# Layer 1's sums, router chain and fill moved between units; layer 0's first five scattered writes issued one step sooner

## The edit

Layer 1, full steps (s0 from 6): the multiply-adds go from units 4, 6, 9, 10 to 4, 5, 7, 8, the two partial sums from 5 and 8 to 6 and 9, the last sum from 13 to 12; the one-hot of ranks (hotr) goes from unit 7 to 11, its input's cast from 10 to 13; x1's statistics from 11 to 10; the router's normalised row (xr) from 9 to 8 on ScalarE, its transposes (XT) from 11 to 10 on TensorE, their copy from 12 to 11; the first bf16 part from 10 to 9; the gathers' pace ends at unit 9 in place of 11.

Layer 1, fill: gathers 5 to 7 of a step are issued at the start of the next one, ahead of the roots; the products and sums go to late units; x2's statistics come ahead of the units; in step 4 the normalised row, Q's projection and the parts go to units 14 and 15, and Q is made in psE[0].

Layer 0: the writes k = 0 to 4 are issued in stage "place", k = 5 to 7 in "post" of the next step; the row numbers are made at unit 5 in place of 8, once in place of twice.

```diff
-PACE = ((0, 2, 4, 6, 8, 10, 12, 14), (2, 3, 4, 5, 6, 8, 10, 11))
+PACE = ((6, 8, 10, 12, 14, 0, 2, 4), (2, 3, 4, 5, 6, 7, 8, 9))
+AT_ONCE = 5
+FULL = 6
 PRODUCTS = (0, 1, 2, 3)
-ADDED = (4, 6, 9, 10)
+ADDED, TWO, ONE, ALL = (4, 5, 7, 8), 6, 9, 12
+def units_of_sum(s0):
+    if s0 >= FULL:
+        return PRODUCTS, ADDED, TWO, ONE, ALL
+    if s0 == FULL - 1:
+        return (8, 9, 10, 11), (10, 11, 13, 14), 12, 13, 15
+    if s0 == FULL - 2:
+        return (12, 13, 14, 15), (15, 15, 15, 15), 15, 15, 15
+    return (8, 9, 10, 11), (15, 15, 15, 15), 15, 15, 15
+AHEAD_OF_ROOTS = 5
...
                 def scatter(k, unit):
-                    if not st.on("post"):
+                    stage = "place" if k < AT_ONCE else "post"
+                    if not st.on(stage):
...
-                    for k in (0, 1, 2, 3):
+                    for k in (5, 6, 7):
                         scatter(k, PACE[L][k])
+                    scatter(0, PACE[L][0])
                     rotated()
-                    for k in (4, 5):
+                    for k in (1, 2):
                         scatter(k, PACE[L][k])
                     remainder()
-                    scatter(6, PACE[L][6])
+                    scatter(3, PACE[L][3])
                     third_part()
-                    scatter(7, PACE[L][7])
-                elif st.on("attn"):
-                    for k in range(K):
-                        gather(k, PACE[L][k])
+                    scatter(4, PACE[L][4])
+                else:
+                    if 0 < st.s0 < FULL:
+                        for k in range(AHEAD_OF_ROOTS, K):
+                            gather(Step(1, st.s0 - 1), k, 0)
+                    if st.s0 >= FULL - 1:
+                        for k in range(K):
+                            gather(st, k, PACE[L][k])
                     remainder()
                     third_part()
-                else:
-                    remainder()
-                    third_part()
-                    for k in range(K):
-                        gather(k, PACE[L][k])
+                    if st.s0 < FULL - 1:
+                        for k in range(AHEAD_OF_ROOTS):
+                            gather(st, k, 0)
...
-                    if u == (10, 12)[L] and st.on("route"):
+                    if u == (10, 11)[L] and st.on("route"):
...
-                    if u == (6, 9)[L] and st.on("route"):
+                    if u == (6, 8)[L] and st.on("route"):
...
-                    if u == 11 - L and st.on("front"):
+                    if u == (15 if filled else (11, 9)[L]) and st.on("front"):
...
-                    if u == 8 and st.on("place") and L == 0:
+                    if u == 5 and st.on("place") and L == 0:
...
-                    if u == 7 and st.on("post") and L == 1:
+                    if u == 11 and st.on("post") and L == 1:
                         v_.tensor_tensor(hotr[:, :, :], over_k(iota_r), over_e(rankf[:, 0, :], P), ALU.is_equal)\
...
-                    if u == 13 - 2 * L and st.on("back"):
+                    if u == 13 - 3 * L and st.on("back"):
...
-                    if u == 10 + L and st.on("route"):
+                    if u == 10 and st.on("route"):
                         b = st.buf("route")
                         product("XT", "route", [(s_xr, st.n("route"))],
...
+                    if u == 15 and st.on("front") and L == 1 and st.s0 == FULL - 2:
+                        q_rows(st)
```

More of the change, by code:

```diff
@@ L144, in before @@
                 i, s = i + len(names), s - 1
+            if (self.L, s, names[i]) == (1, FULL - 2, "Q"):
+                continue
             if 0 <= s - LAG[MISC[self.L][i][1]] < PAIRS and s >= 0:
@@ L688, in scatter, with gather @@
                 def scatter(k, unit):
-                    if not st.on("post"):
+                    stage = "place" if k < AT_ONCE else "post"
+                    if not st.on(stage):
                         return
-                    b = st.buf("post")
+                    b = st.buf(stage)
                     if k == 0:
-                        hold(pool, s_posi, st.n1("post"))
-                        if st.s0 == LAG["post"] + PAIRS - 1:
+                        hold(pool, s_posi, st.n1(stage))
+                        if st.s0 == LAG[stage] + PAIRS - 1:
                             pool.wait_ge(d_zero, 16 * CLEARS)
-                    else:
-                        paced(unit)
-                    g.indirect_dma_start(xs_d[:, :], bass.IndirectOffsetOnAxis(posi[b][:, k:k + 1], 0),
+                    paced(unit)
+                    g.indirect_dma_start(xs_d[:, :], bass.IndirectOffsetOnAxis(row_all[:, row(st.pair(stage) * K + k, 1)], 0),
                                          xr[b][:, 0:T], None).then_inc(d_sent[b], 16)
-                def gather(k, unit):
+                def gather(st, k, unit):
                     if not st.on("load"):
@@ L708, in gather @@
                             hold(pool, s_sum, st.n1("load", 4, k - 3 - 4))
-                    paced(unit)
+                    if st.on("attn"):
+                        paced(unit)
                     g.indirect_dma_start(yg[:, k, :], None, y0_d[:, :],
@@ L839, in max_rows @@
                     a.copy(mhi[h][:, :], psM[item_bank(L, f"mT{h}")][0:16, 0:P]).then_inc(s_mhi[h], 1)
+                filled = L == 1 and st.s0 == FULL - 2
                 for u in range(UNITS):
@@ L851, in body @@
                         a.activation(prob[gr][:, u % 4, :], psE[ring][:, :], ACT.Exp, scale=SCALE).then_inc(s_exp, 1)
-                    if L == 1 and u in PRODUCTS and st.on("comb"):
-                        k = PRODUCTS.index(u)
+                    products = units_of_sum(st.s0)[0]
+                    if L == 1 and u in products and st.on("comb"):
+                        k = products.index(u)
                         if k == 0:
@@ L857, in body @@
                         a.mul(ys[:, k, :], yg[:, k, :], w_all[:, bass.ds(st.pair("comb") * K + k, 1)]).then_inc(s_comb, 1)
-                    if L == 1 and u in (7, 5) and st.on("front"):
-                        b, i = st.buf("front"), (7, 5).index(u)
+                    if L == 1 and u in (15 if filled else 7, 5) and st.on("front"):
+                        b, i = st.buf("front"), 1 if u == 5 else 0
                         act.wait_ge((s_qp, s_kp)[i], st.n("front"))
                         wait(act, s_rem, last(st, "front", back=NB))
-                        a.activation(qk[b][:, i, :], psM[item_bank(1, "QK"[i])][:, 0:T], ACT.Identity,
+                        ps = psE[0] if filled and i == 0 else psM[item_bank(1, "QK"[i])]
+                        a.activation(qk[b][:, i, :], ps[:, 0:T], ACT.Identity,
                                      bias=bias_c[:, 5 + i:6 + i]).then_inc((s_qr, s_kr)[i], 1)
-                    if L == 1 and u == 11 and st.on("post"):
+                    if L == 1 and u == 10 and st.on("post"):
                         act.wait_ge(s_eq, st.n1("post"))
@@ L887, in body @@
                         max_rows("smax", 0)
-                    if u == 6 and (st.on("front") or st.on("route")):
+                    if u == (14 if filled else 6) and (st.on("front") or st.on("route")):
                         act.wait_ge(s_rstd, 4 * st.roots())
-                    if u == 6 and st.on("front"):
+                    if u == (14 if filled else 6) and st.on("front"):
                         b = st.buf("front")
@@ L922, in body @@
                         a.copy(logit[:, :], psM[item_bank(L, "LG")][:, 0:E]).then_inc(s_logit, 1)
-                    if u == 13 and st.on("front"):
+                    if u == (15 if filled else 13) and st.on("front"):
                         b = st.buf("front")
@@ L1077, in rotate, with statistics, moments @@
                                             ALU.add, ALU.mult).then_inc((s_qr, s_kr)[i], 1)
+                def statistics():
+                    dve.wait_ge(s_x2, st.n1("front"))
+                    ch.add(v_.bn_stats(stats[:, 0, :], x2[st.buf("front")][:, :]), "stats0")
+                def moments():
+                    wait(dve, s_xn, last(st, "front"))
+                    ch.join("stats0")
+                    v_.bn_aggr(mv[:, 0, :], stats[:, 0, :]).then_inc(s_mvx, 1)
+                if L == 1 and st.s0 < FULL and st.on("front"):
+                    statistics()
+                    moments()
                 for u in range(UNITS):
@@ L1081, in body @@
                         red(u)
+                    if L == 1 and st.s0 >= FULL and st.on("front"):
+                        if u == 0:
+                            statistics()
+                        if u == 1:
+                            moments()
                     if u == 0 and L == 1 and st.s0 == 0:
@@ L1113, in body @@
                         split_max("smax", 0)
-                    if u == 10 and st.on("place") and L == 1:
+                    if u == 13 and st.on("place") and L == 1:
+                        wait(dve, s_lhs, st.n1("place", 1, 0))
```

(38 more changed lines are left out.)

## The program it belongs to

```python
x = x + _L0_xattn_ref(_layernorm(x, axis=-1), ctx_2048, ...)
x = x + _L0_ffn_ref(_layernorm(x, axis=-1), ...)     # softmax router, top 8 of 64, silu(g) * u, weighted sum
x = x + _L1_xattn_ref(_layernorm(x, axis=-1), ctx_2048, ...)
x = x + _L1_ffn_ref(_layernorm(x, axis=-1), ...)     # the same, with a capacity per expert
```

## Baseline

| | |
|---|---|
| median of 3 runs | 2177.59 us (2172.95 to 2178.35) |
| the profiled execution | 2172.57 us, span 2170.9 us |
| busy, share of the span | PE 79%, DVE 67%, ACT 58%, POOL 45% |
| layer 1's attention, 1250 to 1700 us: busy of 450 us | DVE 399.6, PE 361.5, ACT 330.1, POOL 251.0 |
| layer 1's fill, 1200 to 1250 us: busy of 50 us | POOL 32.3, DVE 22.2, PE 18.7, ACT 14.4 |

### Profiler output for the unedited kernel

How to read it: one execution, slowest core, us unless ns; L and a number is a source line. 1 busy time by engine, 2 the same in 40 slices (tenths; PEclk the granted TensorE clock), 3 DMA queues, 4 the chain that set the end, 5 groups by cost and what they waited for, 6 DMA issues and landing times. The chain is left out here.

```text
span 2170.9 us, 45251 instructions
## 1 busy us (share of the span) xinstructions
PE 1712.9 (79%) x12879; PEld 1125.4 (52%) x12879; DVE 1452.0 (67%) x4556; ACT 1261.4 (58%) x3268; POOL 974.1 (45%) x1114
## 2 busy tenths in 40 slices
PE   4999899998972999999995388777787878856551
PEld 2555555555541788888884144444444444534431
DVE  5888888888853445555434478989898989843331
ACT  1767666666750566666664277777776767731210
POOL 4267666666754000000003665555555554138883
PEclk9999999999995999999997599999999999978996
DMA  5678777777634976666664677886777776358856
GB/s 145 155 209 232 205 195 197 203 194 194 186 112 137 341 231 199 199 199 199 198 192 148 162 172 192 195 207 171 183 178 168 176 173 151 80 144 190 185 97 111
DMA packets 413088, 390.98 MB, mean 180 GB/s; under 512 B 46640, under 2 KB 385072, under 8 KB 412848
## 3 DMA queue, kind: packets, MB, share of 16 engines
q1 hardware_dynamic: 341888, 259.97, 45.3%
q0 software_dynamic: 37904, 90.22, 16.7%
q10 hardware_dynamic: 33056, 37.90, 6.2%
HBM read 233.74 MB, written 170.16 MB: 186 GB/s over the span
## 5 line engine op out<-in xcount | busy, mean ns | idle before, releaser
L851 ACT ACTIVATE prob<-psE 128x512 f32<-128x512 f32 x1024 | 602.9, 597 | 312.1 <-PE psE L1427 263.1
L1042 DVE TENSOR_REDUCE mx<-psS 128x2 f32<-128x512 f32 x1024 | 682.7, 674 | 118.9 <-PE psS L1416 110.5
L710 POOL DMA_INDIRECT yg<-y_d,row_all x256 | 258.3, 1009 | 645.4 <-SPq L373 486.9
L1427 PE MATMUL psE<-q,k 128*128 128x256 bf16 x2048 | 396.4, 276 | 44.9 <-ACT prob L851 33.5
L1416 PE MATMUL psS<-k,q 128*128 128x512 bf16 x1024 | 397.6, 390 | 18.5 <-DMA k<-k_stack_d 9.4
L1532 PE MATMUL psE<-wt,xgT 128*128 (+1 forms) x1536 | 324.2, 334 | 1.3 <-ACT xgT L943 0.9
L1368 DVE TENSOR_TENSOR hid<-sil,psE 128x96 f32<-128x96 f32 x384 | 97.6, 254 | 337.6 <-ACT sil L948 306.3
L698 POOL DMA_INDIRECT xs_d<-xr,posi x256 | 251.3, 982 | 130.4 <-ACT prob L851 86.0
L1427 PEld LDWEIGHTS psE<-q,k 128*128 128x128 bf16 x2048 | 181.6, 98 | 236.5 <-ACT prob L851 97.9
L1443 PE MATMUL psO<-prob,v 128*32 128x256 f32 x4096 | 277.2, 388 | 8.8 <-ACT osb L832 8.8
L943 ACT COPY xgT<-psS 128x256 f32<-128x256 f32 x384 | 144.5, 376 | 208.1 <-PE psS L1526 137.1
(11 more groups left out here) (217 smaller groups left out, 2676.6 us busy)
## 6 DMA issues: line engine op xcount, KB each, us to landing
xg<-xs_d SPq DMA_DIRECT2D x320, 128.0 KB, 2.7
y_d<-y_all SPq DMA_DIRECT2D x320, 128.0 KB, 2.4
q<-q_stack_d SPq DMA_DIRECT2D x128, 256.0 KB
k<-k_stack_d SPq DMA_DIRECT2D x128, 256.0 KB
wt<-in_gu ACTq DMA_DIRECT2D x128, 192.0 KB
q_stack_d<-parts SPq DMA_DIRECT2D x64, 192.0 KB
k_stack_d<-parts SPq DMA_DIRECT2D x64, 192.0 KB
wt<-in_dn ACTq DMA_DIRECT2D x128, 96.0 KB
```

What stands on the lines that cost most here:

```text
L710: g.indirect_dma_start(yg[:, k, :], None, y0_d[:, :], bass.IndirectOffsetOnAxis(row_all[:, row(st.pair("load") * K + k, 1)], 0))\
L851: a.activation(prob[gr][:, u % 4, :], psE[ring][:, :], ACT.Exp, scale=SCALE).then_inc(s_exp, 1)
L1042: v_.tensor_reduce(mx[b][:, bg // 4, :].rearrange("p (h r) -> p h r", h=2)[:, :, (bg % 4) * 2 + tt], psS[(UNITS * (st.s0 - LAG["smax"]) + ...
L1427: ins = m_.matmul(psE[ring][:, i * T:(i + 1) * T], k2[b][:, bg, hh * T + i * P:hh * T + (i + 1) * P], q2[b][:, bg, :], start=True, stop=True)
```

## Expected

The prediction took VectorE, busy 399.6 of 450 us, to set the pace in layer 1's full steps. It summed 16 + 4 + 4 + 3, about 26 us, to 2151 us, between 2127 and 2175, with 0.74 for faster.

## Timing with the edit

The kernel now needs 1.0% more time.

The changed kernel takes 2199.71 us (median of ten runs, 2192.03 to 2205.97) against 2177.45 us for the kernel before (median of ten): ratio 1.0102, 95% interval 1.0081 to 1.0122. It is slower by 1.0%, where 2151 us was predicted. One of the ten runs before took 3402.03 us and counts as a slow run, so it is not in the ratio. The profiled execution took 2202.2 us (before 2172.57), at a mean granted clock of 0.932 (before 0.945).

What follows compares the result with a forecast made beforehand.

Steps and rivals of the forecast that it cites:

- The last sum of x2 falls from 1.01 to 0.42 us: Layer 1's full steps, VectorE: the sum no longer runs beside GpSimd's remainder; 0.59 us in some 27 steps, 16 us.
- TensorE's wait ahead of the router's product goes: Layer 1, TensorE: most of 13.3 us in ten steps ends; a fifth counted, 7 us, partly in the sum's term; 4 added.
- The fill gives 4 us: Layer 1's fill, step 4: scores end sooner behind the 6.6 us waits, but the first exponential awaits Q's copy; 4 us, once.
- layer 0's writes 3 us: Layer 0: five writes of about 1 us leave the last step before the experts; 3 us, since other work drains there too.
- VectorE sets the pace, TensorE is not the limit: Layer 1's full steps: VectorE, busy 399.6 of 450 us, sets the pace; TensorE's wait therefore counts only a fifth.
- The pace two units sooner only lets the remainder end sooner: Layer 1's full steps, GpSimd: with gathers paced two units sooner, the remainder should end before unit 11; no separate size.
- The one-hot fits at unit 11: Layer 1's full steps, VectorE: the moved one-hot, with the sum at unit 12, should fall in the pause before the third part.
- The rival: hotr stretched beside the remainder: Layer 1, unit 11: the one-hot meets GpSimd's remainder, 1.7 us in 27 steps, 46 us against 26 saved; 2198 us; slower 0.13.

## Review

### Why the prediction was wrong

**What made the kernel slower.** The new pace lets GpSimd issue six indirect gathers in a row where it issued five, and TensorE's pair of products around units 7 and 8 of a full step (Q's projection, then the values products) takes longer the longer that row is. Call the time from the start of Q's product to the semaphore of the values products the standstill:

| gathers in the row | standstill |
|---|---|
| none (the last steps, in both kernels) | 1.72 to 1.74 us |
| three, all issued ahead of Q's product (two of eight gathers left out) | 1.72 us |
| five (before; after with the sixth gather a unit later) | 3.53 and 3.36 us (medians) |
| five (after, five steps in which the sixth came later) | 3.23 to 3.44 us |
| six (after, 14 of 24 full steps) | 4.43 to 4.79 us; over all full steps a median of 4.50 |

That gathers run beside the products is not enough: in two steps before, the row had a gap, two gathers ran beside these products all the same, and the standstill was 1.94 and 1.72 us. VectorE waits for the scores behind these products, so its pause grows: in the steps looked at it was idle for 1.73 us behind the one-hot's 1.21 before, and for 3.61 us, with the one-hot gone, after. A step of layer 1 took 23.03 us in place of 21.44, 38 us over 24 steps, against a lead of 11 us when these steps began.

Three runs bear it out. With the sixth gather one unit later and nothing else undone the loss fell from 1.02% to 0.21% (2177.6 us beside 2173.34, the step 22.20 us in place of 23.03). The new pace alone, in the kernel before, made that kernel slower (2203.34 us beside 2173.34, ratio 1.0156). And with two gathers left out of the kernel before, it took 2129.79 us, 2.2% less, and VectorE's idle time ahead of its reductions fell from 38.3 to 9.5 us of 500.

A second, smaller cause is the one-hot of ranks. Before, it ran inside the pause that the standstill makes on VectorE, and cost nothing that the trace shows; after, it stands at unit 11, where VectorE works without a break, beside GpSimd's remainder, and takes 1.54 us. With the sixth gather a unit later the kernel took 2177.6 us; with the one-hot and its cast back at their old units as well, at the same standstill, 2168.82, and the loss was gone (ratio 0.9983, 0.9962 to 1.0004). (With the one-hot and its cast put back and the new pace kept, the loss fell to 0.71%, but there the standstill fell too, to a median of 3.69 us, so that run does not price them.) The two undone together leave the step at 21.99 us, still 0.55 above before though the sum is shorter. A second pause, of 2.48 us from the exponential of unit 11 to that of unit 12 (1.10 before; medians), stands there behind the last three gathers; no run took it away with all else kept.

Point by point:

- *The last sum of x2 falls from 1.01 to 0.42 us, worth 16 us.* Right in the size: its mean went from 0.97 to 0.41 us. But the step did not get shorter: 23.03 us in place of 21.44.
- *TensorE's wait ahead of the router's product goes, worth 4 us.* The wait went: it was 13.3 us from 1400 to 1600 us, and none of that product is left among TensorE's waits there. What it was worth by itself was not measured.
- *The fill gives 4 us and layer 0's writes 3 us.* Under-estimated: layer 1's first exponential starts 15 us sooner. From layer 0's last placing to the end of its last write it took 19.48 us in place of 25.79, so the five writes gave 6.3 us, twice the 3. From layer 1's first gather to its first exponential it took 62.51 us in place of 68.59, so the fill gave 6.1. The last placing itself starts 3.9 us sooner (655.16 in place of 659.02), but between runs with this same layer 0 it lay from 650.67 to 660.86, so that part is not shown to be the change's. At the third step with exponentials 11 us of the lead are left.
- *VectorE sets the pace, TensorE is not the limit, so gathers issued sooner cost nothing.* **This is the step that failed.** VectorE was busy 399.6 of 450 us, and the prediction took its idle tenth for nothing in particular. It had a place: one pause a step, at units 7 and 8, and in the 500 us from 1300 us 33.9 of the 38.3 us ahead of the reductions are put down to the scores' product on TensorE. In that pause TensorE is the limit, though its records show it done; modelled ends hide the standstill, and the wait of what stands behind it shows it. The Trainium skill, "Perfetto Trace Analysis", section "Tensor Engine Instruction (MATMUL, LD_WEIGHTS)", says the same of these ends: they are computed, not observed. This trace agrees: the scores' product ended at 1556.79 by its record, and the reduction that waited for it began at 1559.56.
- *The pace two units sooner only lets the remainder end sooner.* Wrong for the same reason: the pace also sets how many gathers stand in the row ahead of that pause. The sum held no term for this; it measured about 1.1 us of standstill a step where the sixth gather joins the row.
- *The one-hot fits at unit 11.* It was to fall, with the sum, in GpSimd's pause ahead of the third part, and the forecast held nothing for it. In most steps it began 0.75 us into the remainder instead, and it left a place where it cost nothing.
- *The rival: hotr stretched beside the remainder, 2198 us.* The time was near by luck, the cause mostly not: the stretch is 0.3 us a step (1.21 to 1.54), not 1.7. The cast, which the prediction did not price, took 0.67 us in place of 0.16.

Why VectorE's small operations stretch is told by the rows: the sum of x2 takes 0.41 us alone and 1.26 us when the remainder began 0.20 us ahead of it (in the run with the old pace), and the cast 0.16 us alone and 1.10 to 1.15 us when the third part began less than 0.1 us ahead of it. The Trainium skill, "SBUF — State Buffer", section "Who interferes with whom", has a rule for it: VectorE and GpSimd share one pair of ports, and who comes first holds it. These rows agree. Others do not by their records' starts: in most steps of the run with the old pace the sum began about 0.3 us ahead of the remainder, with a gather just before that on GpSimd, and took 1.78 us all the same. That section also says that "PE and ACT never wait on anyone"; it speaks of ports, and here TensorE's products took 2.7 to 3.1 us longer behind a row of six gathers than behind none. No run shows by what a row of gathers reaches TensorE. That part of the cause stays open. Not tried were the gathers issued in short rows through the whole step, gathers from another queue, and hotr at unit 11 in the kernel before.

TensorE's clock is not the main cause in the changed kernel, but it is not apart from it either. From 1260 to 1850 us it was granted at its lower level (1.2 GHz of 2.4) for 64.8 us after, in 19 spells, against 10.2 us in 3 spells before; of the 24 steps 18 after and 3 before hold such a spell. Most of those after begin 0.6 to 2.7 us behind the end of a standstill. The six steps after without one take 22.2 to 23.2 us (22.8 on average), the 21 before without one 19.7 to 21.8 (21.1 on average), so the loss is there without it. With the new pace alone, in the kernel before, the clock weighs more: of the steps with a standstill over 4.4 us the four without a spell take 21.35 to 21.92 us, the eight with one 22.57 to 26.04. There part of what the row of six costs comes by way of the clock; how much was not separated.

And the pace can't be undone by itself: the changed kernel with the old pace took 2205.59 us (ratio 1.0124). Its standstill fell to 3.39 us, but the remainder came later and met the moved sum, whose mean rose to 1.49 us, and the third part met the cast (1.22 us).

### What to carry to other kernels

An engine that is busy nine tenths of a stretch has an idle tenth with a place and a releaser: find it before moving work, since an operation that stands in it was free there in this kernel and cost time elsewhere. When a change lets a queue run sooner, ask not only what ends sooner but what is now issued back to back, and under which work of the other engines. Where a consumer goes on long after its producer's record has ended, go by the consumer.

### What the runs showed of the hardware that was not expected

Indirect gathers that GpSimd issues back to back go with longer TensorE products beside them. The pair of products took 1.72 us with none in the row, or with a row of three that had been issued before them; 3.3 to 3.9 before with five in the row; 4.43 to 4.79 after with six, about 1.1 us for the sixth. With a gap in the row and two gathers beside the products it took 1.72 and 1.94 us. A smaller pause that looks like it stands behind three in a row later in the step (from one exponential to the next 2.48 us in place of 1.10, medians).

VectorE's two-input operation lengthens a gather in turn, when it is there first. In the kernel before, a gather that began 0.6 us after hotr took 1.42 to 1.47 us on GpSimd, those that began 0.07 to 0.39 us after it 1.65 to 1.97, and those that began ahead of hotr kept 0.95.
